# Lane loads, one-hots and masks of the sum layers ahead of the table's store, and ranks by a predicated copy

**Profiler page.** One profiled execution on the slowest core, in us unless ns is written; L12 is line 12 of the kernel. 1 busy time (PEld: TensorE's weight loads), 2 busy tenths in 40 slices (PEclk: granted clock), 3 DMA queues, 4 the chain that ended last, 5 costly groups with the idle time before them and its releaser, 6 DMA issues.

```text
span 2001.2 us, 43243 instructions
## 1 busy us (share of the span) xinstructions
PE 1571.0 (79%) x16685; PEld 1111.1 (56%) x16685; DVE 1461.0 (73%) x4227; ACT 1065.1 (53%) x1826; POOL 939.6 (47%) x956
## 2 busy tenths in 40 slices
PE   0001667688888887788873999999995999999998
PEld 0001667684444454444442777777774777777776
DVE  2998999967999957999977665555553655555554
ACT  0002011016777628777714776666664766666664
POOL 4001100007777707777722665555551655555553
PEclk9999555558999978999995999999998999999999
DMA  1001001028887617778714323232212423232221
GB/s 52 0 0 34 16 2 45 1 75 270 278 261 252 197 36 273 252 258 253 230 33 155 110 90 103 86 102 93 97 59 86 147 86 104 86 103 90 100 75 55
DMA packets 109228, 232.35 MB, mean 116 GB/s; under 512 B 34637, under 2 KB 61195, under 8 KB 109013
## 3 DMA queue, kind: packets, MB, share of 16 engines
q1 hardware_dynamic: 75556, 169.38, 23.7%
q0 software_dynamic: 33456, 60.11, 12.0%
HBM read 195.69 MB, written 33.72 MB: 115 GB/s over the span
## 4 chain that ended last, share of the span: by engine, by line
PE 47%; DVE 29%; POOL 13%; issue 8%; DMA 3%; ACT 0%; SPq 0%; DVEq 0%; POOLq 0%; ACTq 0%
PE ps L2144 21%; PE ps L2130 14%; POOL ring L1818 12%; DVE hots L2352 6%; DVE acc L2464 5%; PE ps L2167 4%; PE ps L2153 3%; DMA ring<-table,list_idx 2%; DVE run_f L2213 1%; PE ps L2155 1%; DVE ring L2447 1%; PE ps L2072 1%; DVE add_f L2211 1%; PE ps L2069 1%; DVE hots L2374 1%
## 5 line engine op out<-in xcount | busy, mean ns | idle before, releaser
L1973 ACT CAST R<-ps 128x384 bf16<-128x384 f32 x1500 | 598.2, 505 | 211.9 <-PE ps L2130 211.9
L2063 PE MATMUL ps<-hot_ring,h_parts 128*128 128x391 bf16 x2400 | 441.4, 334 | 80.3 <-DVE acc L2464 69.5
L2144 PE MATMUL ps<-M,R 128*128 128x200 bf16 x4500 | 430.4, 250 | 1.8 <-issue 1.8
L1818 POOL DMA_INDIRECT ring<-table,list_idx x352 | 349.0, 992 | 156.3 <-issue 105.5
L2144 PEld LDWEIGHTS ps<-M,R 128*128 128x128 bf16 x4500 | 373.8, 98 | 82.8 <-issue 79.3
L2063 PEld LDWEIGHTS ps<-hot_ring,h_parts 128*128 128x128 bf16 x2400 | 223.5, 99 | 298.0 <-issue 96.3
L1836 POOL DMA_INDIRECT RL<-table,lidx_t x250 | 236.6, 946 | 312.4 <-PE ps L2155 264.3
L2464 DVE TENSOR_TENSOR acc<-acc,ps 128x1564 f32<-128x1564 f32 x196 | 347.8, 1776 | 7.7 <-PE ps L2063 7.7
L2591 DVE COPY S<-ps 128x200 f32<-128x200 f32 x250 | 91.8, 367 | 349.6 <-PE ps L2155 349.6
L2130 PE MATMUL ps<-h_parts,hot 128*32 128x384 bf16 x6000 | 293.2, 331 | 32.7 <-issue 22.4
L1839 POOL DMA_INDIRECT RL<-table,lidx_t x250 | 265.9, 1064 | 78.9 <-issue 78.9
(11 more groups left out here) (274 smaller groups left out, 1360.7 us busy)
## 6 DMA issues: line engine op xcount, KB each, us to landing
v_ring<-V_d SPq DMA_DIRECT2D x100, 781.2 KB, 7.1
v<-lane_d SPq DMA_DIRECT2D x62, 768.0 KB
rows<-ring SPq DMA_DIRECT2D x88, 250.0 KB
RL<-table,lidx_t POOLq DMA_INDIRECT x500
ring<-table,list_idx POOLq DMA_INDIRECT x352, 4.9
table<-h_parts SPq DMA_DIRECT2D x6, 384.0 KB
table<-h_parts SPq DMA_DIRECT2D x1, 2304.0 KB
table<-hT SPq DMA_DIRECT2D x1, 1536.0 KB
```

The lines of the kernel that those rows point to most:

```text
L1818: pool.indirect_dma_start(out=ring[:, s, k, :], out_offset=None, in_=table[l], in_offset=bass.IndirectOffsetOnAxis(ap=list_idx[:, at:at + ...
L1973: act.copy(R[:, n % RRING, :], ps[:, n % GRING, 0:3 * D]).then_inc(r_ready, 1)
L2063: mm = pe.matmul(ps[:, 4 * half + n, 0:BANK_N], h_parts[:, i, part, :], hot_ring[:, kk % HRING, c:c + BANK_N], start=(part == 0), stop=(pa ...
L2144: mm = pe.matmul(ps[:, 6, 0:NKEYS], R[:, n % RRING, part * D:(part + 1) * D], M[:, ww % MRING, q, :], start=(q == 0 and part == 0), stop=F ...
```

**Starting point.**

| | us |
|---|---|
| median of 3 runs | 2005.58 |
| lowest and highest | 1999.08, 2010.43 |
| the profiled execution | 2002.98 |
| its span in the trace | 2001.2 |

**Task.**

```python
def _sage_conv_max(x, src, dst, W_l, W_r, b, num_nodes):
    aggr = jax.ops.segment_max(x[src], dst, num_segments=num_nodes)
    out = jnp.where(jnp.isfinite(aggr), aggr, 0.0) @ W_l + b + x @ W_r
    return out / jnp.maximum(jnp.linalg.norm(out, axis=-1, keepdims=True), EPS)

def _rgcn_layer(x, W, SW, b, src, dst, rel):          # 8 relations
    xt = jnp.einsum('nd,rde->rne', x, W)
    agg = jax.ops.segment_sum(xt[rel, src], dst, num_segments=x.shape[0])
    return jax.nn.relu(agg + x @ SW + b)

h = jnp.maximum(_layernorm(x), 0.0)
x = x + _L0_gnn_ref(h, ...)       # relu(_sage_conv_max), twice
h = jnp.maximum(_layernorm(x), 0.0)
x = x + _L1_gnn_ref(h, ...)       # _rgcn_layer, twice
```

**Modification.** On SyncE the first two lane loads of the first sum layer and the relation weights are issued ahead of the store of its table, behind the last slab product of the max layers. For the second sum layer, the first two lane loads are issued ahead of that table's store too, and VectorE makes its first two sets of one-hots and masks behind the last scatter of the first sum layer, ahead of the splitting of the new `h_parts`. In the ranks, for every counter position but the first, a copy predicated on the marks writes the scan into the sum, where before the scan was masked and added; a conversion to integers follows at the end, once for each of the two calls.

```diff
--- before.py
+++ after.py
@@ -1701,27 +1701,27 @@
             max_layer(0)
             store_quads(1, h_m, h_quad, 0)
             max_layer(1)
-            store_quads(2, h_parts[:, :, :, :].rearrange("p i c d -> p i (c d)"), part2_quad, 7)
-
             lanes = lane_d.rearrange("w i c -> (w i c)")
 
-            def sum_layer(m):
-                for s in range(TILES):
+            def load_lanes(m, first, last):
+                for s in range(first, last):
                     ss = TILES * m + s
                     a, z = TILE_WINDOWS * FT * CAP * s, min(TILE_WINDOWS * (s + 1), NW) * FT * CAP
                     if ss >= 2:
                         sp.wait_ge(hot2_ready, ss - 1)
                     sp.dma_start(v2[:, ss % 2, 0:z - a],
                                  lanes[a:z].rearrange("(o n) -> o n", o=1).broadcast_to([P, z - a])).then_inc(v2_in[ss % 2], 16)
-                    if ss == 1:
-                        for tile, w in ((w_rel[0], w1), (w_rel[1], w2)):
-                            sp.dma_start(tile[:, :, :], w.rearrange("r d e -> d r e")).then_inc(w_rel_in, 16)
-
-            sp.wait_ge(hT_out, 21)
-            sum_layer(0)
+
+            sp.wait_ge(slab_full, 4 * SLABS)
+            load_lanes(0, 0, 2)
+            for tile, w in ((w_rel[0], w1), (w_rel[1], w2)):
+                sp.dma_start(tile[:, :, :], w.rearrange("r d e -> d r e")).then_inc(w_rel_in, 16)
+            store_quads(2, h_parts[:, :, :, :].rearrange("p i c d -> p i (c d)"), part2_quad, 7)
+            load_lanes(0, 2, TILES)
+            load_lanes(1, 0, 2)
             sp.wait_ge(part2, 8)
             store_table(3, h_parts[:, :, :, :].rearrange("p i c d -> p i (c d)"))
-            sum_layer(1)
+            load_lanes(1, 2, TILES)
             o_tiles = out[0:FT * P, :].rearrange("(i l) d -> l i d", l=P)
             for q, i0, n in QUADS:
                 sp.wait_ge(res_ready, q + 1)
@@ -2212,11 +2212,12 @@
                                                   op0=ALU.is_equal, op1=ALU.mult))
                     step(dve.tensor_tensor_scan(run_f[:, :], (same if base_bits == 4 else ones_w)[:, :], add_f[:, :], 0.0,
                                                 ALU.mult, ALU.add))
-                    target = sum_f if n == 0 else pick_f
-                    step(dve.scalar_tensor_tensor(out=target[:, :], in0=gid_v[:, :], scalar=float(n), in1=run_f[:, :],
-                                                  op0=ALU.is_equal, op1=ALU.mult))
                     if n:
-                        step(dve.tensor_tensor((sum_i if n == count - 1 else sum_f)[:, :], sum_f[:, :], pick_f[:, :], ALU.add))
+                        step(dve.copy_predicated(sum_f[:, :], add_f[:, :].bitcast(I32), run_f[:, :]))
+                    else:
+                        step(dve.scalar_tensor_tensor(out=sum_f[:, :], in0=gid_v[:, :], scalar=0.0, in1=run_f[:, :],
+                                                      op0=ALU.is_equal, op1=ALU.mult))
+                step(dve.tensor_copy(sum_i[:, :], sum_f[:, :]))
                 step(dve.tensor_tensor(sum_i[:, :], sum_i[:, :], shift[:, :], ALU.logical_shift_right))
                 step(dve.tensor_scalar(nth[:, :], sum_i[:, :], (1 << base_bits) - 1, None, ALU.bitwise_and))
 
@@ -2556,7 +2557,7 @@
             dve.wait_ge(part2_quad, 14)
             dve.wait_ge(hT_out, 21)
 
-            def sum_layer(m):
+            def sum_parts(m):
                 def make_hot(s):
                     ss = TILES * m + s
                     n = (min(TILE_WINDOWS * (s + 1), NW) - TILE_WINDOWS * s) * FT * CAP
@@ -2576,10 +2577,16 @@
                     dve.tensor_scalar(M[:, ww % MRING, CHUNKS + 1, :], key_no[:, :],
                                       lkey_t[:, 1, w:w + 1], None, ALU.is_equal).then_inc(m_ready, 1)
 
-                make_hot(0)
-                masks(0)
-                make_hot(1)
-                masks(1)
+                return make_hot, masks
+
+            def sum_begin(m):
+                make_hot, masks = sum_parts(m)
+                for s in range(2):
+                    make_hot(s)
+                    masks(s)
+
+            def sum_layer(m):
+                make_hot, masks = sum_parts(m)
                 for w in range(NW):
                     ww, g = NW * m + w, w // WGROUP
                     if w % TILE_WINDOWS == 0 and 2 <= w // TILE_WINDOWS + 2 < TILES:
@@ -2593,7 +2600,10 @@
                     if w + 2 < NW:
                         masks(w + 2)
 
+            sum_begin(0)
             sum_layer(0)
+            dve.wait_ge(s_full, NW)
+            sum_begin(1)
             for q, i0, n in QUADS:
                 dve.wait_ge(q_part0, q + 1)
                 dve.tensor_tensor(rest_s[:, i0:i0 + n, :], ps_quad(q, n), h_parts[:, i0:i0 + n, 0, :],
```

**Predicted.** The prediction took VectorE to bound the kernel where the change acts first, in the ranks' serial chain. It summed 11 + 3 + 3 = 17 us off 2005.6, giving about 1988 us, between 1977 and 1999.

**Effect.** Faster: a run takes 0.66% less time than it did.

| | before | after |
|---|---|---|
| median, us | 2004.69 (19 runs) | 1991.66 (19 runs) |
| lowest and highest | 1996.46, 2013.07 | 1981.23, 2005.29 |
| span of the profiled execution | 2001.2 | 1987.4 |

The ratio is 0.9934, with a 95% interval from 0.9912 to 0.9956: 13 us faster, between 9 and 18.

The account below looks back on a forecast made before the run.

Parts of the forecast that it names:

- 11 us at the ranks: Ranks on VectorE: 22 maskings and additions (27 us) give way to predicated copies and conversions, gaining about 11 us in full.
- 3 us at the head of each sum layer: Heads of both sum layers: lanes and one-hots ready earlier, but leftover rows still end last, so 3 us gained at each.
- the sum layers carry the greater part: Rival posed for the follow-up runs: ranks alone would take 1999 us or more, sum layers alone 1998 or less; no chance given.
- The price of a predicated copy: Ranks: each of eleven copies taken at the masking's 1.225 us, 13.5 us together; at 2.29 us each the gain would vanish.
- The conversions: Ranks: two conversions to int32 come in, costing at most 2.5 us together.
- The early start of the gathers: Second sum layer: gathers start 14 us earlier, but leftover rows from the stored table limit the gain to 3 us.
- The 3 us of the first layer: First sum layer: VectorE had waited 7.5 us for lanes, but leftover rows again end last, so 3 us counted.
- the landing of a leftover gather: Second sum layer: 4.9 us to landing, as in the max layers, puts leftover rows there at about 1556.3 us.
- the 6 us would stay: Both sum layers: the 3 us gained at each head were counted in full in the forecast time.

**Why the prediction's sum came out near the time, and which step of it failed.**

The forecast was 1988 us (1977 to 1999), from 11 us at the ranks and 3 us at the head of each sum layer: 17 us less. The measured time is 1991.66 us, 13 us less. What is missing is, by the traces, about the 4.5 us that the second window of each sum layer gave back.

**Main cause: the ranks, as forecast.** VectorE runs the ranks as one chain in which each instruction waits for the one before, and everything else waits for the flag computed from them. Replacing 22 maskings and additions (27.0 us) by 11 predicated copies of 1293 ns and two conversions of 694 ns (15.6 us together) moved the flag from 183.91 to 172.80 us. With this part of the change alone the kernel took 1995.67 us against 2004.69, a ratio of 0.995 (0.9922 to 0.9978); with each predicated copy issued twice in the changed kernel the flag came 14.4 us later and the whole gain was lost (2011.38 us). What the ranks take shows at the end, in full as far as the noise of those timings lets one see: 11.5 us at the flag came out as 9 (4 to 16), and 14.4 as 19.7. That the sum layers carry the greater part is excluded: reordered alone, they left the time at 2005.5 us (between 5 us faster and 6 slower).

**The price of a predicated copy.** The forecast took it at the price of the masking, 1225 ns, having no row of its own; it is 1293. The conversions were bounded at 1.2 us each and took 0.69. The two errors nearly cancel, which is luck: 11 us forecast, 11.1 measured at the flag. The Trainium skill, "VectorE: DVE Perf Modes", section on the TRN2 errata, states for an fp32 `tensor_tensor` add (N + 151) / 0.96 ns; an estimate from it for N = 1024 is 1224 ns, and the trace agrees for the additions that went (1225).

**The early start of the gathers is not the gain, as forecast.** In the second sum layer the gathers began 14 us earlier against the end of the splitting, and the first window ended only 4.9 us earlier: it also needs the leftover rows (those of edges that found no slot), which come from the stored table, and TensorE waited 9.8 us for them. At the first sum layer it waited 6.0 us, and the first window ended 1.5 us earlier. Together 6.4 us, where 3 + 3 was forecast. That these agree is luck too, as the split between the two layers was off. The 3 us of the first layer were taken over from the second without rows of their own, and for the landing of a leftover gather the forecast took 4.9 us from the max layers, while here the product started 3.1 us after the second gather of the second layer was issued and 5.2 us after that of the first.

**The step that failed: that the 6 us would stay.** The forecast ended its account at the first window and counted those microseconds to the end. The window behind the wait gave most of them back: from its predecessor's leftover product to its own it took 5.75 us in both layers, against 3.89 and 3.09 before, together 4.5 us. What is left is -0.4 us in the first sum layer and 2.3 in the second. With the sum layers alone reordered the kernel took 2005.5 us, a ratio of 1.0003 (0.9974 to 1.0031): no difference that the timing shows.

The cause of the giving back is the clock. Over the idle waits of the first and the second layer the granted clock averaged 0.90 and 0.77, and over the windows behind them 0.51 and 0.50 of full speed, the lower of the two levels (1.2 GHz), so that gathers took 2.11 us for 1.16 and scatters 3.09 us for 1.72. With TensorE kept busy through both waits by products that nobody reads (one execution), the clock stayed at 1.00, the times went back to 1.16 and 1.72 us, and the second window ended 2.5 us earlier in each layer. Before, TensorE too came to its gathers out of a long idle stretch (10.4 and 22.4 us) and ran the first 48 of them in 4.03 us, but it went through the first window without a wait and had the clock back by the second. The change cut one idle stretch short and made a new one behind the first gathers, so a slow start is paid twice. The Trainium skill, "TensorE: Matmul & The Clock Gate", in the section on the clock gate, says that "the default state is throttled, and activity releases the throttle", and warns in the section on oscillation of waits for a DMA between bursts of matmuls; the trace agrees, by 0.50 of the full clock behind the 9.8 us wait and 1.00 when the wait was filled.

**What stays noise.** Between the flag and the end of the max layers the six profiled executions took from 891.5 to 908.1 us, in no order that follows the change, while the rests of the sum layers (439.43 and 438.64 us) agreed to 0.05 us in all six. This spread of 17 us is as large as that of the runs of before (1996.46 to 2013.07). Nearly all of it lies in the fp32 products that end each max layer (with the two weights and the bias, and the turning of the lists' ends): TensorE was busy with them for 50.0 us in the shortest of the six stages and 68.1 in the longest, and in the other four the two rise together to within 1.5 us. Eight products with `w_r` took 1.16 us where the granted clock was 1.00 and 2.08 us where it was 0.50. Both lengths are in the trace of before (2.08 in its first max layer) and in that of after (2.08 in its second). What decides between the two levels there stays open. The spread is why a part of 2 to 4 us had to be read from stage lengths in the traces and not from medians.

**What to carry to other kernels.**

Where an engine runs alone, in a chain with everything behind it, an instruction saved is worth its duration at the end: in this kernel that part brought 11.1 of the 13.8 us between the two traces. Start there, and price it by instructions of the same shape. Where an early start only moves an engine to its next wait, count to the instruction that ends the wait, and then one burst further: the burst of matmuls behind an idle wait can run at the lower clock, which here took back 4.5 of 6.4 us. When runs scatter by more than the effect, cut the span at marks that both traces have; stages that agree to 0.01 us leave only the others to explain.

**What was new about the hardware here.**

- A predicated copy of 128x1024 f32 by an int32 mask took 1293 ns, against 1225 for a masking or an addition of that size and 2291 for a scan.
- After an idle wait of 6.0 us, right behind 1.72 us of scatters at the full clock, the next window ran at the lower clock (0.51 of full speed; gathers 2.11 us for 1.16).
- With the sum layers alone reordered, the scatters behind a wait of 5.9 us took 1.72 us and those behind one of 10.4 us took 2.41, where the changed kernel's took 3.09 behind both: how soon the clock comes back differs from run to run, and by it the small gain at the heads (1.9 us in the changed kernel, 3.9 us there).
- In the six traces the length of the max layers' stage differed by 17 us, and nearly all of that lay in one series of fp32 products per layer, of which eight took 1.16 us at a granted clock of 1.00 or 2.08 us at 0.50.
